# Order of ScalarE's queue: one K or Q projection's eviction moved ahead of the state copies and the norm's scale

**Trace summary.** How to read it: one execution, slowest core, us unless ns; L and a number is a source line. 1 busy time by engine, 2 the same in 40 slices (tenths; PEclk the granted TensorE clock), 3 DMA queues, 4 the chain that set the end, 5 groups by cost and what they waited for, 6 DMA issues and landing times.

```text
span 923.3 us, 15483 instructions; the slowest of 8 cores (884.2 to 923.3 us)
## 1 busy us (share of the span) xinstructions
PE 864.8 (94%) x5729; PEld 464.9 (50%) x5729; DVE 375.1 (41%) x876; ACT 354.1 (38%) x745; POOL 137.6 (15%) x183
## 2 busy tenths in 40 slices
PE   3999999999999999999999999999989999999972
PEld 2444554555555555555555554444445666655531
DVE  2332044545445454454544555464543000012254
ACT  0111244655555555565555554102233222213343
POOL 4000011221122211222112222001000000001223
PEclk9999999999999999999999999999999999999997
DMA  8999602123511244111640027938507700031224
GB/s 135 166 171 171 126 1 44 29 38 75 92 30 33 38 86 92 23 34 39 137 93 1 17 83 177 256 109 152 122 1 141 122 13 1 1 68 44 94 116 187
DMA packets 13187, 77.49 MB, mean 84 GB/s; under 512 B 1712, under 2 KB 1712, under 8 KB 5936
## 3 DMA queue, kind: packets, MB, share of 16 engines
q0 software_dynamic: 8928, 57.51, 34.7%
q1 hardware_dynamic: 4176, 18.90, 5.3%
HBM read 124.47 MB, written 9.44 MB: 145 GB/s over the span
## 4 chain that ended last, share of the span: by engine, by line
PE 83%; DVE 6%; ACT 5%; issue 4%; DMA 1%; DVEq 0%; POOL 0%; POOLq 0%; ACTq 0%
PE p L225 58%; PE no L225 16%; PE tb L225 5%; PE aw L225 2%; ACT scrb_a L269 2%; PE st L225 1%; DVE x_a L245 1%; DMA xst_a<-x_main 1%; DVE bst_a L1015 1%; DVE xfm_a L257 1%; ACT kq_a L275 1%; ACT gt_a L269 1%; ACT mv_a L269 0%; DVE okb_a L245 0%; DVE ms_a L260 0%
## 5 line engine op out<-in xcount | busy, mean ns | idle before, releaser
L225 PE MATMUL p<-s_a,xfm_a 128*128 128x512 bf16 x1152 | 260.4, 379 | 8.9 <-ACT kq_a L275 8.9
L225 PEld LDWEIGHTS p<-s_a,xfm_a 128*128 128x128 bf16 x1152 | 110.5, 98 | 135.2 <-issue 12.5
L566 POOL TENSOR_TENSOR ng_a<-ng_a,gt_a 128x512 f32<-128x512 f32 x36 | 45.7, 1269 | 308.1 <-ACT gt_a L269 255.3
L245 DVE TENSOR_TENSOR awm_a<-aw,cbs 128x1024 bf16<-128x1024 f32 (+1 forms) x38 | 44.4, 1168 | 111.9 <-PE aw L225 111.9
L225 PE MATMUL p<-x2fm_a,s_a 128*128 128x384 bf16 x512 | 87.4, 326 | 0.0
L225 PE MATMUL p<-s_a,ofm_a 128*128 128x512 bf16 x352 | 79.6, 379 | 1.8 <-DVE x_a L245 1.8
L225 PE MATMUL p<-xfm_a,wq_a 128*128 128x384 bf16 x384 | 66.2, 326 | 0.0
L225 PE MATMUL p<-xfm_a,wk_a 128*128 128x384 bf16 x384 | 64.4, 326 | 0.0
L225 PEld LDWEIGHTS p<-x2fm_a,s_a 128*128 128x128 bf16 x512 | 48.3, 97 | 31.7 <-issue 0.6
L225 PEld LDWEIGHTS p<-s_a,ofm_a 128*128 128x128 bf16 x352 | 33.8, 98 | 40.0 <-issue 1.9
L225 PE MATMUL no<-s_a,ofm_a 128*128 128x512 bf16 x224 | 51.0, 379 | 0.0
(11 more groups left out here) (146 smaller groups left out, 1127.2 us busy)
## 6 DMA issues: line engine op xcount, KB each, us to landing
s_a<-w1p POOLq DMA_DIRECT2D x10, 1024.0 KB, 12.8
x_a<-x_main SPq DMA_DIRECT2D x9, 1024.0 KB, 11.1
s_a<-wvp POOLq DMA_DIRECT2D x8, 1024.0 KB, 13.0
s_a<-wgp POOLq DMA_DIRECT2D x8, 1024.0 KB, 12.7
s_a<-wop POOLq DMA_DIRECT2D x8, 1024.0 KB, 13.0
y<-x_a SPq DMA_DIRECT2D x16, 512.0 KB, 2.7
xst_a<-x_main POOLq DMA_DIRECT2D x9, 512.0 KB, 27.9
wq_a<-wqp POOLq DMA_DIRECT2D x4, 1024.0 KB, 8.0
```

The source lines that it names most:

```text
L225: return t.matmul(out, lhsT, rhs, start=start, stop=stop, is_transpose=tp, skip_group_check=skip)
L245: return vop(lambda v: v.tensor_tensor(out, a, b, op), waits)
L566: g_tok[it] = gop(lambda e: e.tensor_tensor(b, b, gt.ap(0, 512), ALU.mult), [sg, n])
```

**Old kernel.**

| what | value |
|---|---|
| time, median of 3 runs | 924.24 us (922.14 to 924.28) |
| profiled execution, its own time | 924.83 us |
| its span, slowest core (core 2) | 923.3 us |
| spans of the even cores | 922.7, 923.3, 919.9, 922.6 us |
| spans of the odd cores | 884.2, 887.1, 888.9, 887.1 us |
| TensorE matmul busy, core 2 | 864.8 us (94%) |
| VectorE, ScalarE, GpSimd busy | 375.1, 354.1, 137.6 us |

**Computes.**

```python
q, k, v, s = x @ Wq, x @ Wk, x @ Wv, clip(x @ Ws)        # per head: 64, 64, 128, 64 wide
ok = scan_k(q * scale, k, p, g)                          # p, g from cumlogsumexp(s)
ov = scan_v(softmax(ok), v, p, g)
o  = ov * rsqrt(mean(ov**2) + EPS) * g_norm_weight       # per head
o  = o * silu(x @ Wg)
x  = layernorm(x + o @ Wo)
x  = layernorm(x + ffn(x))                               # 8 low-rank experts, softmax-mixed
```

**Patch.** In each iteration the first entry of `f2`, if it is a K or Q projection, is now emitted right behind ScalarE's squares, its matmuls and its eviction both. TensorE's own order stays as it was, since nothing else is emitted for it between the two places. What changes is ScalarE's order: the first K or Q eviction of an iteration stood behind `state_out_s` and `act_rs`, and now stands ahead of both. A second K or Q projection in the iteration stays behind them. `kq_free` is set earlier in the emission, with the same value.

```diff
         if b_o:
             q = act_sq(wi, b_o)
+        if j < NIT and c == NM - 1:
+            kq_free[g % 2] = [np_mm[j]]
+        ahead = [f for f in f2[:1] if f[0] in "kq"]
+        for f in ahead:
+            run(f)()
         if b_np:
             sm_end(j, ex)
         if b_o:
@@
         if b_o:
             act_rs(wi)
-        if j < NIT and c == NM - 1:
-            kq_free[g % 2] = [np_mm[j]]
-        for f in f2:
+        for f in f2[len(ahead):]:
             run(f)()
         pend_g = [run(f) for f in f3]
```

**Forecast.** TensorE was taken to set the even cores' pace, its recurring wait being for K evictions before G. 924.24 - 8.9 - 0.3 = 915.0 us, put at 915.2 for a small remainder, range 912.8 to 918.5 us.

**Outcome.** Faster: a run takes 1.3% less time than it did.

| | before | after |
|---|---|---|
| time, median (lowest to highest) | 924.26 us (922.14 to 925.17, 4 runs) | 911.55 us (911.40 to 912.38, 4 runs) |
| ratio after to before | | 0.9866, 95% interval 0.9851 to 0.9880 |
| profiled execution, its own time | 924.83 us | 911.44 us |
| its span, slowest core | 923.3 us (core 2) | 909.8 us (core 0) |
| spans of the odd cores | 884.2 to 888.9 us | 884.5 to 886.8 us |

The change is faster by 12.7 us.

A forecast was written before the change was run, and what follows sets the result against it.

The forecast's parts named there:

- The main cause: Double-projection iterations: G waits for the first projection's bank, its eviction stuck behind the scale; moving it removes all ten waits.
- the term for those waits: TensorE's ten waits in front of G projections, in iterations with two K or Q projections: 8.9 us gained in total.
- with one projection nothing is gained: Iterations with one K or Q projection: the eviction also moves without delaying the scale, but nothing is gained.
- the sum had 0.3 for them: In front of the scores: one TensorE wait of 0.3 us, ended by an eviction of Q, counted as gained.
- the sum of 915.0 us: Whole kernel: 924.24 us less 8.9 for the G waits and 0.3 for the scores wait.
- for a small remainder: Whole kernel: forecast put at 915.2 us instead of the summed 915.0 us.
- The rival: ScalarE: early eviction delays copies and scale 0.48 us in 36 iterations, costing 17.3 us, time 932 us; slower: chance 0.01.

**Why the prediction was right in its mechanism and short in its sum.**

**The main cause holds.** The kernel got 12.7 us faster, and 11.65 us of that is measured in the loop over chunks. In an iteration with two K or Q projections, the G projection takes the bank of the first one, and that one's eviction stood on ScalarE behind the norm's scale, which waited 1.27 us for VectorE's sum of squares. TensorE waited for the bank. The changed order evicts while ScalarE would have sat idle, so G starts with nothing to wait for. With only these ten iterations changed, the loop went from 446.3 to 435.7 us, 10.6 us. With the eviction put back behind the state copies and only ahead of the scale, the loop was 434.67 us, the same as with the full change: it is the scale's wait that held the eviction back, and the copies made no difference.

**The failed step: the term for those waits was mis-sized.** The prediction took the ten waits at the 8.9 us of idle time that the row gives. They cost 10.5 to 10.6 us. A row's idle time begins at the end of the last matmul, and this end is modelled by the profile, not observed. By this model a 384-column matmul lasts 326 ns, while 32 of them in a row, up to the next start, take 5.20 us, 163 ns each. So in an unbroken stream each matmul starts about 0.16 us before the modelled end of the one ahead of it, and a wait loses this overlap on top of its idle time: from the first K to the first G matmul it was 6.18 us with the wait and 5.20 without, 0.98 for a wait shown as 0.81. A kernel that delayed the eviction in ten steps gave the same: nine idle times of 0.21 to 0.62 us went with periods longer by 0.36 to 0.78 us, 0.15 to 0.17 more each. Ten times 0.16 to 0.17 us is the 1.6 us that were missing here. The Trainium skill, page "TensorE: Matmul & The Clock Gate", section "Single matmul latency", puts about 166 ns of a warm matmul's latency (at 2.4 GHz) beside its columns; the 0.15 to 0.17 us that a wait costs here beyond its idle time are of that size. Its section "Step-by-step: what each phase is for" says that the drain overlaps the next matmul's fill; no row here shows drain or fill by itself.

**The second failed step: "with one projection nothing is gained".** Changed alone, the single-projection iterations shortened the loop by 1.2 us, where the sum had 0.3 for them. The scores at the start of the next iteration need the newest Q ahead of a new tile of tokens or a new group, eleven times in all. At ten of these the late eviction held TensorE back too little for a row of waits: before, one eviction began at 453.57 us and took 0.47, the scores started at 454.19 with no bracket, and yet that period was 11.51 us against 11.39 after. The search for waits in the rows of waits could not find these; a comparison of like periods could. At the eleventh, a wait of 0.27 us was shown, and its period fell by 0.34 or 0.35 us, so in front of the scores a wait cost only 0.07 us beyond what was shown.

**The last 1 us** is outside the loop. The loop accounts for 11.65 of the 12.7 us, and 1.6 us for the ten waits, 0.9 for the single projections and 1.0 outside the loop make up the 3.5 us by which the sum of 915.0 us was too high. In the variants the gain in time differed from the gain in the loop by -0.4 (double iterations alone), +1.7 (single ones alone) and +0.4 us (behind the copies), with the code outside the loop the same. In the two profiles, the slowest core began the loop at 110.8 us before and 108.4 after. Of these 2.4 us, 0.8 lie ahead of TensorE's first matmul, which waited for a load until 10.74 us before and 9.96 after. The rest lies between it and the loop, and goes with the clock that TensorE was granted from 12 to 40 us. Of the 24 even cores in the profiles of both kernels and the four variants, eleven had a mean granted clock of 1.00 there (2.4 GHz throughout) and took 96.3 to 98.2 us from the first matmul to the loop; twelve had 0.94, so were at 1.2 GHz for a part of it, and took 99.5 to 100.1. The slowest core before was one of the twelve; the slowest one after had 0.88 and took 98.5 us. Both kernels have 1.00 in the loop itself, so the 11.65 us are not the clock's. Core 4 before, with 1.00 in the start-up, had a span of 919.9 us, and the three such cores after had 908.1 to 909.1, which is 10.8 to 11.8 us less, about what the loop gives. So in the profiles the part of the gain beyond the loop is the luck of the start-up and not the change's work; that this holds for the last 1 us between the medians too is likely, not shown. On the slowest core before, TensorE was busy for 1.11 of the 3 us from 26 to 29 us at a granted clock of 1.00, and the clock was 0.62 from 29 to 32; why it drops on some cores was not traced. The 0.2 us kept back "for a small remainder" had the wrong sign.

**The rival fell.** The prediction's way to a slower kernel was that the early eviction holds back the state copies and the scale by 0.48 us in each iteration. No period got longer by more than 0.02 us where the eviction was moved without added delays; the scale still found ScalarE waiting for VectorE, 0.90 us in place of 1.27. TensorE's own order did not change, and the odd cores, which set no end, kept their spans.

**What to carry to other kernels.**

In an engine that works in program order, put the instruction that frees a bank ahead of one that waits for another engine; here the eviction of 0.48 us fitted into a wait of 1.27 us, and what it passed cost nothing. Price a wait of TensorE by the distance from start to start against an undisturbed stretch, not by the idle time of the row: here each wait in front of G cost about 0.16 us more than shown, and delays up to 0.27 us were not shown at all. In a loop, compare periods of like iterations, since that finds them. Before an idle time is read, count the instructions of its row: a first matmul that is missing from the trace added 0.22 us to each of these waits on two of the four even cores.

**What the runs showed of the hardware.**

TensorE started the G projection 0.62 us after the start of the eviction that freed its bank (149.30 or 493.43 us to 149.92 or 494.05), of which the eviction itself is 0.48 us. In the loop of the changed kernel TensorE has no idle time left: it is busy for 434.7 of 434.7 us on core 0, and for 436.9 of 446.3 us on core 2 of the kernel before. The periods of like iterations agree within 0.02 us over the even cores and executions, while the start of the loop varies by over 3 us: a loop of this sort can be measured far finer by its rows than by the time of the kernel.
